# Three banks for the maxima's score products, the fourth for preparation and routing, in the causal layer of a two-layer transformer kernel

## The chip, the core and the metric

The kernel runs on one core of one Trainium2 chip. The metric is device time in microseconds for one execution. A core has TensorE (PE; the loading of its weights has rows of its own, PEld), VectorE (DVE), ScalarE (ACT), GpSimd (POOL) and SyncE (SP), which here only issues DMAs. The engines run their own programs and meet at semaphores. PE writes its results into PSUM, which has eight banks of 512 float32 per partition; DVE and ACT read them there.

## The reference, cut to what matters

The input is 16 batches of 512 tokens of width 128. Layer 1 ("decayed") is attention with a decay on the scores; layer 2 ("causal") is causal attention with rotary positions, then a mixture of 8 experts of which each token uses two.

```
x = x + layernorm(decayed_attention(layernorm(x)))      # 16 heads of 8, latent keys and values
h = u + causal_attention(rmsnorm(u, g1)) @ wo           # u = layernorm(x); 16 heads of 8
p = softmax(rmsnorm(h, g2) @ w_router); the two largest, rescaled to sum 1
x = x + layernorm(h + sum of the two experts, silu(gate) * up, down)
```

## The kernel before

The kernel does layer 1 over all 16 batches, then the attention and the routing of layer 2 over all 16 batches (in the same program, one batch after the other, without a break), then the experts. The change concerns the second of these three stretches.

A batch is worked in four groups g of four heads, a group in 16 steps u, written (g, u). The order on every engine is written out by hand: a function `body` for each engine runs over g and u, and says with `if (g, u) == ...` what else is issued at a step. Three batches overlap: b is attended, p = b+1 is prepared (norm, transposes, queries, keys, values), b-1 is finished and b-2 is routed to its experts. In a step of the causal layer PE issues

- `score_for_max`: a 512-column score product for the row maxima of unit u. DVE reduces it (line 967, `junk<-score...`, result in `maxima`) and counts `a_maxed`. PE may write a bank again when the product that stood in it is reduced: `a_bank` returns the bank and the length of the ring, and PE waits for `a_maxed` of the unit that many steps before.
- `score_minus_max`: the same scores, of a group two behind, with the maxima as extra rows, into the upper halves of two buffers `score_b`. ACT takes the exponential (line 709, `b_exped`); PE's product of step u waits for the exponential of step u-2.
- in steps 0, 4, 8 and 12 `sum_values`, eight small products (line 555), after POOL has masked the diagonal (line 1097).

Once a group, POOL splits the maxima (lines 1108 to 1117, `max_chain`), PE transposes them (line 580, `maxt_made`), ACT copies them out (line 719, `max_t`, `maxt_taken`), SP loads them into the rows of `near` (line 392), and the next group's step 0 needs them. ACT copies the sums at step 6 (line 700), PE transposes them at step 10 (line 589, `ot_made`), DVE divides (lines 1010 and 1015, `ot_taken`).

PSUM's eight banks are `score_a` (two), `score_b` (two buffers of two banks), `heads_sum` and `bank`. In the causal layer the ring of the maxima's products runs over four banks: both `score_a` and the lower halves of both `score_b`. All other products of PE go through the one `bank`, each after the reader of the one before is done (`take_bank`, a chain of semaphores). For a batch that is routed these are, in this order:

- group 0: maxima (step 6), `ht` transposes for routing (8, line 645), sums (10), router logits (12, line 652)
- group 1: transposes of the next batch (1, line 600), queries (4, line 605), maxima (6), rotated queries (8, line 609), sums (10), counts of tokens per expert (12, line 660; they end when DVE has numbered the tokens, line 916, `numbered`), keys (14, line 613)
- group 2: rotated keys (2, line 617), maxima (6), sums (10), output transposes (14)
- group 3: output projection (2, line 630), maxima (6), sums (10), values (14, line 636)

The next batch's keys then go through POOL (sum with the rotated part, line 1190; third term, line 1196), ACT (lines 755 and 759) and DVE (line 1046), are stored by SP (line 404), and loaded again as `near` (line 409), which step (0,0) of the next batch waits for. POOL also issues the eight scatters of a routed batch, at steps 3, 7, 11 and 15 of groups 2 and 3 (line 1135), in the same queue.

In what follows a batch of the causal layer is cut in two: its *first part* runs from PE's first product at (0,0) to the exponential of (1,15), its *second part* from there to the next batch's (0,0). Batches 2 to 14 of the causal layer are routed and followed by another one. Batch 1 routes nothing.

Of the kernel before, what the change touches and what calls it, by code (L numbers as in the profile page):

```python
# [16 lines left out]
P = 128  # L17
# [61 lines left out]
def max_tile(u):  # L79

    return u // HEADS_PER_GROUP, u % HEADS_PER_GROUP ^ 1

# [37 lines left out]
def attention_program(nc, t, decayed, sems, base, bounded=None):  # L120
# [43 lines left out]
    with ctx:  # L164
# [177 lines left out]
        logits = bank[:, 0:QT * EXPERTS].rearrange("p (t e) -> p t e", t=QT)  # L342
        place_ps, total_ps = logits, bank[:, QT * EXPERTS:(QT + 1) * EXPERTS]
# [139 lines left out]
        def _(pe):  # L483
# [78 lines left out]
            def body(b, par, ka, kp, kn):  # L562
                p, q = b + 1, b - 1

                free = [(v_taken, b + 1) if ka else (ot_taken, 4 * b - 3) if kp else (fold_taken, 4 if decayed else 0)]

                def take_bank(taken, value):
                    wait(pe, *free[0])
                    free[0] = (taken, value)

                for g in range(GROUPS):
                    now, before = finishing(b, g, par, ka, kp), flushed(b, g, par, ka, kp)
                    maxed = scored(b, g, par, ka, kp)
                    for u in range(UNITS):
                        if maxed and u == MAX_TURN_AT[maxed[3]]:
# [8 lines left out]
                        if u == 10 and before:  # L584
# [7 lines left out]
                        if (g, u) == TURN_AT.get(kn):  # L592
                            take_bank(xt_taken, p + 1)
# [5 lines left out]
                            for qt in range(QT):  # L599
                                last = nc.tensor.transpose(bank[:, P * qt:P * (qt + 1)], src[:, qt, :], ident[:, :])  # L600
                            last.then_inc(xt_made, 1)
                        if (g, u) == QUERIES_AT.get(kn):
                            take_bank(q_taken, p + 1)
                            pe.wait_ge(xt_taken, p + 1)
                            nc.tensor.matmul(bank[:, :], wq[kn][:, :], x_t[:, :], start=True, stop=True)\
                              .then_inc(q_made, 1)
                        if (g, u) == (1, 8) and kn == CAUSAL:
                            take_bank(qrot_taken, p - decayed + 1)
                            nc.tensor.matmul(bank[:, :], wq_rot[:, :, :].rearrange("p h d -> p (h d)"), x_t[:, :],
                                             start=True, stop=True).then_inc(qrot_made, 1)  # L610
                        if (g, u) == (1, 14) and kn:
                            take_bank(k_taken, p + 1)
                            nc.tensor.matmul(bank[:, :], wk[kn][:, :], x_t[:, :], start=True, stop=True)\
                              .then_inc(k_made, 1)
                        if (g, u) == (2, 2) and kn == CAUSAL:
                            take_bank(krot_taken, p - decayed + 1)
# [1538 lines left out]
```

## Time and profile before

| | us |
|---|---|
| runs | 2675.63, 2690.45, 2700.53 (median 2690.45) |
| profiled execution, its own time | 2696.98 |
| its span, first to last instruction | 2695.2 |
| PE busy / DVE busy / ACT busy / POOL busy | 2152.2 / 1808.3 / 1537.0 / 1246.0 |
| mean granted clock of PE, share of full speed | 0.874 |

The profile shows one execution. Busy times are unions over an engine's instructions. A row of the timeline gives start, duration, engine, line, operation, output and inputs, and in square brackets how long the engine stood idle before it and what ended that. The granted clock of TensorE has two levels here, 2.4 GHz (1.00) and 1.2 GHz (0.50); a mean of c over a stretch says that a share of 2(1-c) of it ran at the lower one.

### The profile page before, as it was taken

To read this page: it belongs to the slowest core of one execution; us is meant where nothing else is said; L and a number is where in the kernel's file an instruction comes from. 1 tells how busy PE (TensorE), PEld (TensorE's weight loads), DVE (VectorE), ACT (ScalarE), POOL (GpSimd) and SP (SyncE) were. 2 spreads that over 40 slices of the span, in tenths; PEclk is the share of its full clock that TensorE was granted. 3 is DMA by queue.
4 is the path that set the end of the run, shared out by engine and by line. 5 is a ranking of instruction groups with operands and counts; after the bars stand their busy time and mean duration, and the time that the engine had idled before them with its cause. 6 is when DMAs were issued, how large, how long until landed. Compare 5 with 4: busy or idle time off the path is not lost. (4 is left out here: it accounts for less than half of the span.)

```text
span 2695.2 us, 59972 instructions
## 1 busy us (share of the span) xinstructions
PE 2152.2 (80%) x15467; PEld 888.2 (33%) x15467; DVE 1808.3 (67%) x6242; ACT 1537.0 (57%) x2969; POOL 1246.0 (46%) x2065
## 2 busy tenths in 40 slices
PE   2788878887878888888888888888888886499980
PEld 0233323232323222332222222222222222388870
DVE  3787778787777777767666666666665662466647
ACT  1577777677777777766554454545444553244433
POOL 1354444454444444444444444444443443255557
PEclk9999999899999999998877777778777886699995
DMA  4444444444444434423323222223222221543216
GB/s 121 100 108 108 108 109 108 104 108 110 108 109 105 108 97 109 97 66 72 72 73 73 71 68 61 67 60 77 63 59 70 72 56 33 190 144 116 76 47 187
DMA packets 247281, 248.69 MB, mean 92 GB/s; under 512 B 22487, under 2 KB 217001, under 8 KB 246761
## 3 DMA queue, kind: packets, MB, share of 16 engines
q1 hardware_dynamic: 237832, 225.91, 32.8%
q0 software_dynamic: 9088, 18.89, 2.3%
q8 instruction: 114, 1.87, 0.3%
q14 instruction: 247, 2.02, 0.3%
HBM read 131.07 MB, written 115.20 MB: 91 GB/s over the span
## 5 line engine op out<-in xcount | busy, mean ns | idle before, releaser
L709 ACT ACTIVATE probs<-score_b 128x640 f32<-128x640 f32 (+4 forms) x2048 | 1119.0, 569 | 779.8 <-PE score_b L537 484.8
L967 DVE CUSTOM_DVE_ANT_0 junk<-score_a,decay 128x512 bf16<-128x512 f32 x1024 | 683.7, 686 | 241.6 <-PE score_a L514 206.0
L514 PE MATMUL score_a<-near 48*128 48x512 bf16 x1552 | 631.4, 420 | 210.9 <-DVE maxima L967 155.4
L555 PE MATMUL heads_sum<-probs,values 128*9 128x256 f32 (+3 forms) x6144 | 581.7, 485 | 0.1
L537 PE MATMUL score_b<-near 51*128 51x512 bf16 x1024 | 424.4, 459 | 46.9 <-ACT probs L709 42.3
L514 PEld LDWEIGHTS score_a<-near 48*128 48x128 bf16 x1552 | 146.6, 95 | 791.5 <-DVE maxima L967 568.8
L967 DVE CUSTOM_DVE_ANT_0 junk<-score_a,causal 128x128 bf16<-128x128 f32 (+3 forms) x528 | 255.1, 488 | 209.7 <-PE score_a L514 187.7
L1097 POOL TENSOR_SCALAR_AFFINE_SELECT probs<-probs 128x512 f32<-128x512 f32 x256 | 163.2, 637 | 451.6 <-ACT probs L709 451.3
L1090 POOL TENSOR_SCALAR_AFFINE_SELECT probs<-probs 128x512 f32<-128x512 f32 x256 | 176.7, 690 | 380.8 <-ACT probs L709 380.7
L967 DVE CUSTOM_DVE_ANT_0 junk<-score_b,causal 128x128 bf16<-128x128 f32 x496 | 236.8, 487 | 123.0 <-PE score_b L514 119.1
L531 PE MATMUL score_b<-near 51*128 51x128 bf16 (+3 forms) x1024 | 307.2, 309 | 1.9 <-DMA far<-split_terms 0.6
L533 PE MATMUL score_b<-far 51*128 51x512 bf16 (+3 forms) x1024 | 296.7, 304 | 0.0
L1790 POOL DMA_INDIRECT returned_rows<-y_out,rows x156 | 153.2, 982 | 153.4 <-DVE y_out L1697 116.1
L555 PEld LDWEIGHTS heads_sum<-probs,values 128*9 128x9 f32 x6144 | 119.9, 91 | 238.0 <-issue 221.9
L514 PE MATMUL score_b<-near 48*128 48x512 bf16 x496 | 183.8, 450 | 0.2 <-DVE maxima L967 0.2
L967 DVE DVE_READ_ACCUMULATOR2_ANT maxima<- 128x1 f32 x2048 | 168.9, 82 | 0.0
L1092 POOL TENSOR_SCALAR_AFFINE_SELECT probs<-probs 128x512 f32<-128x512 f32 x256 | 162.4, 635 | 0.0
L1522 ACT ACTIVATE gated<-gate_ps 128x512 f32<-128x512 f32 x117 | 69.7, 596 | 156.2 <-PE gate_ps L1452 155.1
L1135 POOL DMA_INDIRECT gathered_rows<-att_picked,att_target x120 | 128.8, 1073 | 31.7 <-issue 31.4
L537 PEld LDWEIGHTS score_b<-near 51*128 51x128 bf16 x1024 | 83.2, 96 | 179.3 <-ACT probs L709 145.3
L1196 POOL TENSOR_TENSOR parts<-scaled,parts 128x512 bf16<-128x512 f32 x96 | 111.0, 1156 | 31.9 <-ACT parts L759 31.0
L1464 PEld LDWEIGHTS down_ps<-w_down,hidden 128*128 128x128 f32 x936 | 110.3, 192 | 3.0
(245 smaller groups left out, 3055.1 us busy)
## 6 DMA issues: line engine op xcount, KB each, us to landing
near<-split_terms SPq DMA_DIRECT2D x128, 384.0 KB
split_terms<-parts SPq DMA_DIRECT2D x96, 384.0 KB
split_terms<-parts SPq DMA_DIRECT2D x96, 256.0 KB
far<-split_terms SPq DMA_DIRECT2D x256, 96.0 KB, 2.5
split_terms<-parts SPq DMA_DIRECT2D x96, 128.0 KB
rows<-gathered_rows SPq DMA_DIRECT2D x39, 264.0 KB, 2.7
x_in<-in_x SPq DMA_DIRECT2D x32, 256.0 KB, 3.1
rows<-returned_rows SPq DMA_DIRECT2D x32, 256.0 KB, 3.5
```

What stands on the lines that cost most here:

```text
L514: nc.tensor.matmul(ps[:, 0:keys], head_rows(par, Q_UP, h, TERM_ROWS)[:, P * qt:P * (qt + 1)], head_rows(par, K_DOWN, h, TERM_ROWS)[:, 0:ke ...
L531: nc.tensor.matmul(ps[:, SEQ - cut:SEQ], head_rows(par, K_DOWN, h, ROWS)[:, keys], head_rows(par, Q_UP, h, ROWS)[:, 0:cut], start=True, st ...
L533: nc.tensor.matmul(ps[:, SEQ:2 * SEQ - P * kt], head_rows(par, K_UP, h, ROWS)[:, keys], head_rows(par, Q_DOWN, h, ROWS)[:, P * kt:SEQ], st ...
L537: nc.tensor.matmul(ps[:, SEQ:2 * SEQ], head_rows(par, K_DOWN, h, ROWS)[:, keys], head_rows(par, Q_UP, h, ROWS)[:, :], start=True, stop=True)\
L555: last = nc.tensor.matmul(heads_sum[32 * j:32 * j + HD + 1, first:end], values[par][:, kt, HEADS_PER_GROUP * g + j, :], probs[:, slot, at: ...
L709: nc.scalar.activation(probs[:, u, 0:wide], score_b[u % 2][:, first:first + wide], ACT.Exp).then_inc(b_exped, 1)
L967: nc.vector.tensor_tensor_reduce(out=junk[:, u % 4, 0:keys], in0=ps[:, 0:keys], in1=table, scale=1.0, scalar=NEG, op0=op, op1=ALU.max, acc ...
L1090: nc.gpsimd.affine_select(out=low, in_=low, compare_op=ALU.is_ge, fill=0.0, base=0, pattern=[[0, HEADS_PER_GROUP], [-1, P]], channel_multi ...
L1092: nc.gpsimd.affine_select(out=high, in_=high, compare_op=ALU.is_ge, fill=0.0, base=-1, pattern=[[0, HEADS_PER_GROUP], [1, P]], channel_mul ...
L1097: nc.gpsimd.affine_select(out=diag, in_=diag, compare_op=ALU.is_ge, fill=0.0, base=0, pattern=[[0, HEADS_PER_GROUP], [1, P]], channel_mult ...
L1135: nc.gpsimd.indirect_dma_start(t["gathered"], bass.IndirectOffsetOnAxis(ap=target[par][:, k, qt:qt + 1], axis=0), picked[par][k][:, qt, :] ...
L1790: nc.gpsimd.indirect_dma_start(t["returned"], bass.IndirectOffsetOnAxis(ap=rows[i % 8][:, c, TOKEN_AT:TOKEN_AT + 1].bitcast(U32), axis=0), ...
```

## The change

In the causal layer the ring of the maxima's products has three banks (both `score_a` and the lower half of `score_b[0]`). The lower half of `score_b[1]` becomes a bank of its own, `prep_bank` and `route_bank`, for the preparation's and the routing's products; `bank` keeps the transposes of the maxima and of the sums, the output transposes and the output projection. Two chains of semaphores take the place of the one. Where 64 units don't divide by three, at (3,15) and (0,1), the ring is two long. The transposes of the maxima move from step 6 to step 8 on PE and ACT, those of the sums from 10 to 11 on PE and DVE, the counts from (1,12) to (1,11), the keys from (1,14) to (1,15), the rotated keys from (2,2) to (2,3) and POOL's sum of the keys from (2,3) to (2,4). A batch that follows the decayed layer keeps the old places.

```diff
+def max_turn(kind, kp):
+    return 8 if kp == CAUSAL else MAX_TURN_AT[kind]
...
+            i = UNITS * g + u
+            banks = score_a + [score_b[0][:, 0:SEQ]]
             if ka == DECAYED or (kp == DECAYED and g < 2):
                 return score_a[u % 2], 2
-            first = kp == DECAYED and g == 2 and u < 2
-            return (score_a + [s[:, 0:SEQ] for s in score_b])[u % 4], 2 if first else 4
+            if kp == DECAYED and i in (32, 33, 34):
+                return banks[(1, 0, 1)[i - 32]], (1, 3, 2)[i - 32]
+            if i in (0, 1, 2, 63):
+                return banks[(0, 1, 2, 1)[i % 60]], (4, 2, 4, 2)[i % 60]
+            return banks[i % 3], 3
+
+        route_bank = score_b[1][:, 0:SEQ]
+        prep_bank = route_bank
...
+                if kp == CAUSAL:
+                    free = [(ot_taken, 4 * b - 3)] + ([(v_taken, b + 1)] if ka else [])
+                prep = prepared_in(kp)
+                prep_free = route_free = [(v_taken, b + 1) if ka else (numbered, 4 * (b - 2 - decayed) - 2)]
+
+                def take(home, taken, value):
+                    for used in home:
+                        wait(pe, *used)
+                    home[:] = [(taken, value)]
...
+                def take_prep(taken, value):
+                    take(prep_free if kp == CAUSAL else free, taken, value)
...
-                        if maxed and u == MAX_TURN_AT[maxed[3]]:
+                        if maxed and u == max_turn(maxed[3], kp):
...
-                        if u == 10 and before:
+                        if u == (11 if kp == CAUSAL else 10) and before:
...
-                        if (g, u) == (1, 14) and kn:
-                            take_bank(k_taken, p + 1)
+                        if (g, u) == ((1, 15) if kp == CAUSAL else (1, 14)) and kn:
+                            take_prep(k_taken, p + 1)
...
-                            if (g, u) == (1, 12):
-                                take_bank(numbered, 4 * c + 2)
+                            if (g, u) == (1, 11):
+                                take(route_free, numbered, 4 * c + 2)
```

On PE, steps 6 to 8 of group 0 of a routed batch, before (`score_a0`, `score_a1` and the two `score_b` in rows of line 514 are the ring of four; line 580 turns the maxima, line 645 is the routing's transposes):

```order
L580 MATMUL bank<-ident_bf,max_parts 12x128 x4
L514 MATMUL score_b0<-near0 128x512
L537 MATMUL score_b0<-near1 128x512
L514 MATMUL score_b1<-near0 128x512
L537 MATMUL score_b1<-near1 128x512
L645 MATMUL bank<-ident,att_picked0_0 128x128 x4
L514 MATMUL score_a0<-near0 128x512
L537 MATMUL score_b0<-near1 128x512
L555 MATMUL heads_sum<-probs,values1 9x512 x4
```

and the same steps now (lines 530, 553, 571, 607 and 672 are the former 514, 537, 555, 580 and 645):

```order
L530 MATMUL score_a0<-near0 128x512
L553 MATMUL score_b0<-near1 128x512
L530 MATMUL score_a1<-near0 128x512
L553 MATMUL score_b1<-near1 128x512
L607 MATMUL bank<-ident_bf,max_parts 12x128 x4
L672 MATMUL score_b1<-ident,att_picked0_0 128x128 x4
L530 MATMUL score_b0<-near0 128x512
L553 MATMUL score_b0<-near1 128x512
L571 MATMUL heads_sum<-probs,values1 9x512 x4
```

The maxima's transposes stand two steps later, next to the routing's, which are in another bank, and the three banks of the ring follow each other in line 530.

On ACT, steps 6 to 9 of the same group, before (line 700 copies the sums, 719 the maxima, 735 the routing's transposes):

```order
L700 ACTIVATE heads_t<-heads_sum 128x512
L709 ACTIVATE probs<-score_b0 128x384
L719 ACTIVATE max_t1<-bank 12x512
L728 ACTIVATE att_picked0_1<-y,att_rms 128x128 x2
L709 ACTIVATE probs<-score_b1 128x384
L709 ACTIVATE probs<-score_b0 128x256
L735 ACTIVATE att_h_t<-bank,att_g2 128x512
L709 ACTIVATE probs<-score_b1 128x256
```

and now:

```order
L728 ACTIVATE heads_t<-heads_sum 128x512
L737 ACTIVATE probs<-score_b0 128x384
L756 ACTIVATE att_picked0_1<-y,att_rms 128x128 x2
L737 ACTIVATE probs<-score_b1 128x384
L737 ACTIVATE probs<-score_b0 128x256
L747 ACTIVATE max_t1<-bank 12x512
L763 ACTIVATE att_h_t<-score_b1,att_g2 128x512
L737 ACTIVATE probs<-score_b1 128x256
```

The copy of the maxima (now line 747) has moved behind the exponentials of steps 7 and 8.

On PE, steps (1,13) to (2,0), before (line 613 is the keys):

```order
L514 MATMUL score_a1<-near0 128x512
L537 MATMUL score_b1<-near1 128x512
L613 MATMUL bank<-x_t,wk_f 128x512
L514 MATMUL score_b0<-near0 128x512
L537 MATMUL score_b0<-near1 128x512
L514 MATMUL score_b1<-near0 128x512
L537 MATMUL score_b1<-near1 128x512
```

and now (line 640 is the keys):

```order
L530 MATMUL score_b0<-near0 128x512
L553 MATMUL score_b1<-near1 128x512
L530 MATMUL score_a0<-near0 128x512
L553 MATMUL score_b0<-near1 128x512
L640 MATMUL score_b1<-x_t,wk_f 128x512
L530 MATMUL score_a1<-near0 128x512
L553 MATMUL score_b1<-near1 128x512
```

One more pair of score products stands ahead of the keys.

## Rows read from the trace of the kernel before

**Rows 1.** Busy time by stretch: from:to, length, engines (instructions), granted clock, DMA share, GB/s

```profile
1213.50:1265.00 51.50, 45.82 (x321) 14.93 (x321) 39.36 (x171) 32.50 (x79) 23.25 (x47) 1.00 0.40 90
1265.00:2178.00 913.00, 768.24 (x4499) 244.25 (x4499) 587.38 (x2483) 455.02 (x1105) 420.42 (x713) 0.78 0.29 69
1966.30:2009.40 43.10, 36.16 (x182) 10.55 (x182) 25.24 (x109) 18.83 (x47) 12.28 (x23) 0.64 0.06 19
2009.40:2038.70 29.30, 26.78 (x166) 9.62 (x165) 19.79 (x83) 15.66 (x39) 19.58 (x32) 0.83 0.62 142
2111.20:2148.00 36.80, 28.75 (x186) 9.10 (x190) 24.35 (x107) 18.27 (x45) 12.59 (x23) 0.88 0.09 25
2148.00:2177.90 29.90, 24.81 (x166) 8.54 (x165) 21.02 (x87) 16.53 (x40) 21.34 (x34) 0.92 0.59 130
```

**Rows 2.** Groups of PE's instructions, 1265 to 2178 us: busy, mean ns | idle before, ended by

```profile
L537 PE MATMUL score_b<-near 51*128 51x512 bf16 x832 | 351.2, 464 | 39.2 <-ACT probs L709 35.9 <-DMA near<-max_t 1.3
...
L613 PE MATMUL bank<-x_t,wk_f 128*128 128x512 f32 x26 | 25.2, 1070 | 24.0 <-DVE expert_base L916 24.0
L580 PE MATMUL bank<-ident_bf,max_parts 128*12 128x128 bf16 x208 | 23.0, 242 | 14.3 <-DVE scaled L1027 9.2 <-POOL max_parts L1117 4.7
...
L609 PE MATMUL bank<-x_t,wq_rot 128*128 128x512 f32 x26 | 18.0, 779 | 10.8 <-ACT max_t L719 10.8
...
L652 PE MATMUL bank<-att_router,att_h_t 128*128 128x8 f32 x104 | 16.2, 282 | 16.8 <-DVE o L1015 16.8
...
L645 PE MATMUL bank<-ident,att_picked 128*128 128x128 f32 x52 | 12.4, 381 | 11.0 <-ACT max_t L719 11.0
...
L660 PE MATMUL bank<-att_chosen,att_earlier_bf 128*128 128x8 bf16 x52 | 5.3, 170 | 14.0 <-DVE o L1015 14.0
```

**Rows 3.** Timeline of SP: loads of `near` for batches 3 and 15

```profile
1320.98 1.87 SPq L409 DMA_DIRECT2D near<-split_terms  x4
...
2165.44 1.87 SPq L409 DMA_DIRECT2D near<-split_terms  x4
```

**Rows 4.** Timeline of POOL, batch 14, second part

```profile
2148.12 0.63 POOL L1097 TENSOR_SCALAR_AFFINE_SELECT probs<-probs 128x512 f32<-128x512 f32 x1 [6.57 <-ACT probs L709]
...
2156.66 1.28 POOL L1190 TENSOR_TENSOR scaled<-scaled 128x512 f32<-128x512 f32 x1
...
2158.69 1.50 POOL L1135 DMA_INDIRECT gathered_rows<-att_picked,att_target  x1 [0.17 <-issue]
2160.22 1.18 POOL L1196 TENSOR_TENSOR parts<-scaled,parts 128x512 bf16<-128x512 f32 x1
```

**Rows 5.** Timeline of SP, batch 14, second part

```profile
2155.81 1.49 SPq L392 DMA_DIRECT2D near<-max_t  x2
2161.49 1.58 SPq L404 DMA_DIRECT2D split_terms<-parts  x3
```

**Rows 6.** Timeline of ACT, batch 14, second part

```profile
2155.15 0.57 ACT L719 ACTIVATE max_t<-bank 12x512 bf16<-12x512 bf16 x1
...
2157.97 0.63 ACT L755 ACTIVATE parts<-scaled 128x512 bf16<-128x512 f32 x1 [1.88 <-POOL scaled L1190]
...
2159.36 0.63 ACT L759 ACTIVATE parts<-scaled 128x512 bf16<-128x512 f32 x1 [0.21 <-DVE scaled L1046]
```

**Rows 7.** Timeline of PE, batch 14: keys, a late product of group 3, and batch 15's first

```profile
2142.85 0.39 PE L514 MATMUL score_a<-near 48*128 48x512 bf16 x1
...
2145.10 1.29 PE L613 MATMUL bank<-x_t,wk_f 128*128 128x512 f32 x2 [1.86 <-DVE expert_base L916]
...
2171.76 0.38 PE L514 MATMUL score_a<-near 48*128 48x512 bf16 x1
...
2177.88 0.37 PE L514 MATMUL score_a<-near 48*128 48x512 bf16 x1 [2.57 <-DMA near<-split_terms]
```

**Rows 8.** Timeline of DVE, batch 14: steps (1,13) and (3,9)

```profile
2143.43 0.69 DVE L967 CUSTOM_DVE_ANT_0 junk<-score_a,causal 128x512 bf16<-128x512 f32 x1 [0.30 <-PE score_a L514]
...
2144.04 0.69 DVE L1046 TENSOR_TENSOR scaled<-scaled,parts 128x512 f32<-128x512 f32 x1
...
2144.89 0.16 DVE L916 TENSOR_TENSOR expert_base<-expert_base,bank 128x8 f32<-128x8 f32 x1
...
2171.46 0.08 DVE L967 DVE_READ_ACCUMULATOR2_ANT maxima<- 128x1 f32 x1
```

**Rows 9.** Groups of PE's instructions in the decayed layer, 110 to 1150 us

```profile
L514 PE MATMUL score_a<-near 48*128 48x512 bf16 x966 | 363.0, 393 | 165.2 <-DVE maxima L967 142.7 <-issue 18.7 <-DMA near<-split_terms 1.0
```

More of the change, by code:

```diff
@@ L341, in attention_program @@
         scattered = [sem(f"att_scattered{i}") for i in range(2)]
-        logits = bank[:, 0:QT * EXPERTS].rearrange("p (t e) -> p t e", t=QT)
-        place_ps, total_ps = logits, bank[:, QT * EXPERTS:(QT + 1) * EXPERTS]
+        logits = route_bank[:, 0:QT * EXPERTS].rearrange("p (t e) -> p t e", t=QT)
+        place_ps, total_ps = logits, route_bank[:, QT * EXPERTS:(QT + 1) * EXPERTS]
         def routed(b, kp):
@@ L565, in body @@
                 free = [(v_taken, b + 1) if ka else (ot_taken, 4 * b - 3) if kp else (fold_taken, 4 if decayed else 0)]
+                if kp == CAUSAL:
[6 more added lines that the diff above has]
+                    home[:] = [(taken, value)]
                 def take_bank(taken, value):
-                    wait(pe, *free[0])
-                    free[0] = (taken, value)
+                    take(free, taken, value)
+                def take_prep(taken, value):
+                    take(prep_free if kp == CAUSAL else free, taken, value)
                 for g in range(GROUPS):
@@ L599, in body @@
                             for qt in range(QT):
[L600 removed]
+                                last = nc.tensor.transpose(prep[:, P * qt:P * (qt + 1)], src[:, qt, :], ident[:, :])
                             last.then_inc(xt_made, 1)
                         if (g, u) == QUERIES_AT.get(kn):
[L603 removed]
+                            take_prep(q_taken, p + 1)
@@ L604, in body @@
                             pe.wait_ge(xt_taken, p + 1)
-                            nc.tensor.matmul(bank[:, :], wq[kn][:, :], x_t[:, :], start=True, stop=True)\
+                            nc.tensor.matmul(prep[:, :], wq[kn][:, :], x_t[:, :], start=True, stop=True)\
                               .then_inc(q_made, 1)
                         if (g, u) == (1, 8) and kn == CAUSAL:
-                            take_bank(qrot_taken, p - decayed + 1)
-                            nc.tensor.matmul(bank[:, :], wq_rot[:, :, :].rearrange("p h d -> p (h d)"), x_t[:, :],
+                            take_prep(qrot_taken, p - decayed + 1)
@@ L614, in body @@
                               .then_inc(k_made, 1)
-                        if (g, u) == (2, 2) and kn == CAUSAL:
-                            take_bank(krot_taken, p - decayed + 1)
-                            nc.tensor.matmul(bank[:, :], wk_rot[:, :, :].rearrange("p h d -> p (h d)"), x_t[:, :],
+                        if (g, u) == ((2, 3) if kp == CAUSAL else (2, 2)) and kn == CAUSAL:
+                            take_prep(krot_taken, p - decayed + 1)
+                            nc.tensor.matmul(prep[:, :], wk_rot[:, :, :].rearrange("p h d -> p (h d)"), x_t[:, :],
@@ L641, in body @@
                             if (g, u) == (0, 8):
-                                take_bank(ht_taken, c + 1)
+                                take(route_free, ht_taken, c + 1)
                                 pe.wait_ge(picked0, c + 1)
                                 for qt in range(QT):
-                                    last = nc.tensor.transpose(bank[:, P * qt:P * (qt + 1)], picked[par][0][:, qt, 0:D],
+                                    last = nc.tensor.transpose(route_bank[:, P * qt:P * (qt + 1)], picked[par][0][:, qt, 0:D],
                                                                ident[:, :])
@@ L734, in body @@
                                 wait(act, logits_made, c)
-                                nc.scalar.activation(h_t[:, :], bank[:, :], ACT.Copy, scale=g2[:, 0:1]).then_inc(ht_taken, 1)
+                                nc.scalar.activation(h_t[:, :], route_bank[:, :], ACT.Copy, scale=g2[:, 0:1]).then_inc(ht_taken, 1)
                             if (g, u) == (0, 15):
@@ L1004, in body @@
                                 last.then_inc(xn_ready, 1)
-                        if u == 10 and before:
+                        if u == (11 if kp == CAUSAL else 10) and before:
                             s = GROUPS * before[0] + before[1]
@@ L1187, in body @@
                               .then_inc(scaled_ready, 1)
-                        if (g, u) == (2, 3) and kn == CAUSAL:
+                        if (g, u) == ((2, 4) if kp == CAUSAL else (2, 3)) and kn == CAUSAL:
                             wait_apart(pool, pool_passed, krot_taken, p - decayed + 1)
```

43 lines of the change are left out of this document (24 added, 19 removed).

## The prediction

> **What bounds the kernel now.** I read the causal layer first by stretch [rows 1]. Over batches 2 to 14 PE is busy 768.24 of 913 us, more than any other engine, but at a mean clock of 0.78, so 44% of this time ran at 1.2 GHz. The load of `near` is issued 13 times from 1320.98 to 2165.44 [rows 3], so a batch takes 844.46/12 = 70.4 us. Batch 1, which routes nothing, takes 51.5 us, at full clock throughout. Nearly 19 us a batch thus go with the routing, far more than its few small products can cost.
>
> A batch has two parts of different kinds. The second takes 29.3 us in batch 12 at clock 0.83 and 29.9 us in batch 14 at 0.92 [rows 1]: the clock does not matter, because a chain beside PE sets it. In batch 14 POOL's mask of (1,15) starts at 2148.12, the scatters stand in POOL's queue ahead of the two key instructions, the last key term starts at 2160.22 [rows 4], SP stores it at 2161.49 [rows 5], the load follows at 2165.44 [rows 3] and PE, which has waited 2.57 us for it, goes on at 2177.88 [rows 7]. What makes PE faster there only lengthens its wait. The first part takes 43.1 us in batch 12 at clock 0.64 and 36.8 us in batch 14 at 0.88; here PE is in front, with its stalls. On average it is 70.4 less the mean 29.6 of the two second parts, 40.8 us.
>
> The stalls of PE that belong to the one `bank` [rows 2]: maxima transposes behind queries and POOL, 14.3 us; routing transposes behind the copy of the maxima, 11.0; rotated queries behind the same copy, 10.8; router logits behind the division of the sums, 16.8; counts behind the same, 14.0. Together 66.9 us, or 5.1 us a batch over 13. All lie in the first part. The keys' 24.0 us, 1.8 a batch, is another kind: DVE has to number the tokens first, and the numbering reads what the counts wrote.
>
> **The change, part by part.** No instruction is added or left out, and no duration changes; all is in waits.
>
> *The first part's clock.* Between batches 12 and 14 the first part falls by 6.3 us, and its time at 1.2 GHz from 0.72 x 43.1 = 31.0 us to 0.24 x 36.8 = 8.8 us: 0.284 us lost for each us at 1.2 GHz. Drawn to none, the first part would be 34.3 us with all its stalls, and the mean of 40.8 corresponds to 22.9 us at 1.2 GHz. This line through two batches is an estimate.
>
> *Stalls that go.* The logits and counts no longer follow the sums' transposes, and the routing transposes and rotated queries no longer follow the maxima's copy: the other bank was last read by the values or by DVE's work on the queries, steps earlier. The maxima at step 8 find POOL's split done and nobody in their bank since the last group's division. That is -5.1 us a batch. The step after is a new question: the sums' transposes at 11 wait for the copy of the maxima, which ACT now makes after the exponential of step 8. PE has the eight sum products of step 8 and two pairs of score products in between, ACT one exponential and a copy of 0.57 us [rows 6], so I cost it at nothing; without that cover it would be the 0.57 us.
>
> *The keys.* In batch 14 PE's product of step 13 starts at 2142.85 and the keys at 2145.10 [rows 7]; DVE fills that time with the maximum (from 2143.43), the subtraction (2144.04) and the numbering, whose last instruction ends at 2145.05 [rows 8]. The keys now have one more pair of products ahead of them, which PE needs anyway, but DVE's chain is as long. The gain lies between nothing (DVE was held up by the same late counts and comes no earlier) and all of 1.8; one pair of products is some 0.4 us at full clock, and I take -0.4.
>
> *The shorter ring.* PE may be two products ahead of DVE instead of three. The rows of before show no stall on DVE's maxima in line 537 or 514 of this layer, so the lower end is nothing. The nearest upper end is the decayed layer, with a ring of two and the longest form of the maximum in all units: 142.7 us [rows 9] in 966/64 = 15.1 batches, 9.5 us a batch. In group 3 of batch 14, at full clock and without stalls, the product at (3,12) starts at 2171.76 [rows 7], and the maximum that a ring of three would make it wait for, that of (3,9), ends at 2171.46 + 0.08 [rows 8]: 0.22 us to spare. So I take a value near the lower end, 1.0 us a batch, the two places where the ring is two long included. A further 0.7 us I put in for score products that wait for the exponentials more often once PE is less held up elsewhere; that wait costs 35.9 us, 2.8 a batch, now [rows 2], which with nothing is its other end.
>
> *The second part.* Moving the keys by a step doesn't lengthen it: POOL's sum of the keys starts right behind a scatter. But the copy of the maxima of group 2 now stands between ACT's two key copies (2157.97 and 2159.36), where it used to be ahead of them [rows 6], and its two loads (1.49 us of SP, at 2155.81) move towards the store at 2161.49 [rows 5]. Bounds: nothing, if POOL's scatter until 2160.19 [rows 4] covers it, and 0.57 + 1.49 = 2.1 us a batch if neither is covered. I take +0.5.
>
> *Sum.* A first part at full clock: 34.3 - 5.1 - 0.4 + 1.0 + 0.7 = 30.5 us. How long it runs at 1.2 GHz lies between the 8.8 us of batch 14, which had all its stalls, and the mean of 22.9. The wait for `near` at the batch's start stays, the keys' wait mostly, the five between them go; I take 14 us, which adds 4.0: 34.5 us, 6.3 less than now. With the second part -5.8 us a batch, 13 times: -75. Batch 15 loses most of the same stalls (-4) and batch 1 those without routing (-1): -80 us. The decayed layer and the experts are untouched. 2696.98 - 80 = 2617 us against the profiled execution; this lies 6.5 us above the median of the runs, so the forecast is **2610 us**, 3.0% less.
>
> **The rivals.** *The clock stays as it is.* Then the first part is 30.5 + 0.284 x 22.9 = 37.0 us, 3.3 us less than now net of the second part, 43 + 4 = 47 us in all: 2643 us. For it: it needs little to fall, as the wait for `near` and the wait for the keys, either near 2 us, remain. Against it: batch 1 had `near` behind it too and stayed at 1.00. The Trainium skill, "TensorE: Matmul & The Clock Gate", section "A second HAM failure mode: psum-queue depth-cycling", describes a kernel that goes through its PSUM banks in a cycle, idles briefly and often, and so swings between the two clocks; a narrower cycle speaks for this rival, though group 3 shows full clock with the 0.22 us to spare.
>
> *The second part takes some of it back.* With 2.1 us in place of 0.5 the gain is 4.2 a batch, 55 + 5 = 60 us: 2630 us. For it: SP, ACT and POOL are all in that chain in order; against it: the gap of 5.7 us between SP's loads and its store.
>
> *The ring of three costs what the ring of two costs in the decayed layer.* Place: PE's product for the maxima, above all in steps 12 to 15, where the maximum takes 0.69 us, and behind DVE's extra work in group 1. Price: 9.5 instead of 1.0 us, in 15 batches. The batch then gains nothing: -5.8 + 8.5 = +2.7, 13 times, +35; batches 1 and 15 +12: 2738 us, 1.8% slower. It decides from 6.8 us a batch, some 0.1 us for each of the 64 products. Against it: the maxima take 0.4 to 0.7 us here for three of the four row blocks and the sums' products give DVE time in every fourth step.
>
> That the change doesn't do what it says is excluded by the order: the rows named stand in the other bank and at the new steps.
>
> **How the numbers follow.** Forecast 0.56, clock as it is 0.20, second part 0.13, ring 0.10, anything else 0.01. The lower end: 6 us at 1.2 GHz, the keys' wait all gone, the ring 0.3 and nothing for the second part make 34.3 - 5.1 - 1.8 + 0.3 + 0.7 + 1.7 = 30.1, -10.7 a batch, -145 us: 2545, of which I keep 2550 as the range's end. The upper end: clock as it is, the ring 2 and the second part 1, 34.3 - 5.1 - 0.4 + 2.0 + 0.7 + 6.5 = 38.0, -1.8 a batch, -27 us with the other batches: 2663, and with the ring's milder cases 2670. About 1%, 27 us, is what a measurement of this kernel can tell from no change. Faster by more than that: the forecast, three quarters of the clock's case and 0.08 of the second part's, 0.79; within it 0.14, with a third of the ring's case; slower 0.07.
>
> **What the profile would show.** If right: the idle times ahead of logits, counts, routing transposes, rotated queries and maxima transposes are near nothing; the keys' stays above 1 us; a batch from load of `near` to load of `near` takes 64 to 65 us with a second part of 29 to 31; the clock over the same batches is above 0.80; PE's idle time by DVE's maxima in the causal layer is under 1.5 us a batch. Wrong would be: idle time of the products for the maxima by DVE in the place of what went (ring), a first part above 37 us with the stalls gone (clock), or a load of `near` more than 19 us behind POOL's mask of (1,15), against 17.3 now (second part).

## The result

The changed kernel takes 2568.06 us (median of 4 runs, 2563.71 to 2573.02); the kernel before took 2691.59 on the same chip. The ratio is 0.9548 [0.9499, 0.9596]. The forecast was 2610, range 2550 to 2670. The profiled execution took 2568.94 us, span 2567.1, mean clock 0.912 (before 0.874).

Line numbers have moved: maxima's products L530, score minus maximum L553, sums L571, maxima transposes L607, rotated queries L636, keys L640, routing transposes L672, logits L679, counts L687.

The first fence shows the changed kernel by stretch, columns as in [rows 1]: batches 2 to 14; the first parts of batches 3 and 12; the second part of batch 12; group 1 of batch 12; batch 15 and the causal layer's end.

```profile
1270.40:2063.40 793.00, 697.27 (x4499) 235.88 (x4499) 584.60 (x2483) 453.99 (x1105) 417.95 (x714) 0.88 0.34 79
1328.30:1357.50 29.20, 25.56 (x184) 8.88 (x182) 25.05 (x109) 18.84 (x48) 12.88 (x24) 0.99 0.12 37
1879.80:1911.80 32.00, 28.57 (x186) 9.35 (x190) 24.18 (x105) 18.39 (x45) 11.61 (x23) 0.86 0.10 28
1911.80:1940.40 28.60, 24.73 (x167) 8.62 (x165) 20.75 (x87) 16.52 (x40) 20.52 (x34) 0.91 0.62 137
1894.50:1911.30 16.80, 13.94 (x98) 4.42 (x98) 14.66 (x60) 8.97 (x21) 5.28 (x10) 0.96 0.12 33
2063.40:2142.10 78.70, 71.07 (x484) 23.24 (x484) 43.63 (x197) 47.89 (x121) 33.86 (x66) 0.83 0.07 21
```

Group 1 of batch 12, and batch 15 with the layer's end, in the kernel before:

```profile
1983.40:2008.60 25.20, 21.26 (x98) 5.49 (x96) 13.85 (x62) 8.64 (x22) 5.21 (x10) 0.57 0.08 22
2177.90:2269.90 92.00, 80.45 (x484) 25.29 (x484) 44.45 (x197) 48.05 (x121) 33.16 (x66) 0.70 0.06 18
```

The routed batches fell from 912.9 us (70.2 each) to 793.0 (61.0): 119.9 of the span's 128.1 us. Batch 2 starts 5.4 us later than before, and from batch 15 to the program's end it is 517.3 - 503.7 = 13.6 us less, 13.3 of them by the last rows of the two fences. The same 4499 PE instructions are busy for 697 us in place of 768 [rows 1]: that is the clock. It shows most in group 1 of a batch, whose 98 products now run at 0.96 in place of 0.57.

PE's groups in these batches, columns as in [rows 2]:

```profile
L553 PE MATMUL score_b<-near 51*128 51x512 bf16 x833 | 326.0, 428 | 39.9 <-ACT probs L737 36.3 <-DMA near<-max_t 2.8
L530 PE MATMUL score_a<-near 48*128 48x512 bf16 x560 | 223.4, 427 | 22.7 <-DMA near<-split_terms 14.2 <-DVE maxima L996 5.5 <-ACT probs L737 2.3
...
L607 PE MATMUL bank<-ident_bf,max_parts 128*12 128x128 bf16 x208 | 22.6, 239 | 0.0
L640 PE MATMUL score_b<-x_t,wk_f 128*128 128x512 f32 x26 | 17.2, 748 | 29.8 <-DVE expert_base L944 29.8
...
L636 PE MATMUL score_b<-x_t,wq_rot 128*128 128x512 f32 x26 | 14.6, 644 | 0.0
...
L672 PE MATMUL score_b<-ident,att_picked 128*128 128x128 f32 x52 | 14.1, 424 | 0.0
L679 PE MATMUL score_b<-att_router,att_h_t 128*128 128x8 f32 x104 | 13.8, 259 | 0.0
...
L687 PE MATMUL score_b<-att_chosen,att_earlier_bf 128*128 128x8 bf16 x52 | 5.1, 167 | 0.0
```

All five waits named in [rows 2] are 0.0. The keys' wait is the exception: 29.8 us, where it was 24.0. The load of `near` is now waited for a little longer, 14.2 us (L530); the kernel before has 11.9:

```profile
L514 PE MATMUL score_a<-near 48*128 48x512 bf16 x417 | 195.5, 469 | 11.9 <-DMA near<-split_terms 11.9
```

Batch 13's keys, PE then DVE, answer to [rows 7, 8]:

```profile
1970.03 0.38 PE L530 MATMUL score_a<-near 48*128 48x512 bf16 x1
1972.55 1.12 PE L640 MATMUL score_b<-x_t,wk_f 128*128 128x512 f32 x2 [2.15 <-DVE expert_base L944]
```

```profile
1970.20 0.69 DVE L996 CUSTOM_DVE_ANT_0 junk<-score_a,causal 128x512 bf16<-128x512 f32 x1
...
1970.91 0.66 DVE L996 CUSTOM_DVE_ANT_0 junk<-score_b,causal 128x512 bf16<-128x512 f32 x1
...
1971.49 0.69 DVE L1075 TENSOR_TENSOR scaled<-scaled,parts 128x512 f32<-128x512 f32 x1
...
1972.34 0.15 DVE L944 TENSOR_TENSOR expert_base<-expert_base,score_b 128x8 f32<-128x8 f32 x1
```

PE is there some 2 us ahead of DVE: two maxima and the subtraction stand in DVE's queue ahead of the numbering, which reads the bank that the keys want.

The second part of batch 13, by engine, answers to [rows 4 to 7]:

```profile
1981.37 1.27 POOL L1219 TENSOR_TENSOR scaled<-scaled 128x512 f32<-128x512 f32 x1
...
1983.39 1.50 POOL L1164 DMA_INDIRECT gathered_rows<-att_picked,att_target  x1 [0.17 <-issue]
1985.02 1.15 POOL L1225 TENSOR_TENSOR parts<-scaled,parts 128x512 bf16<-128x512 f32 x1
```

```profile
1982.68 0.63 ACT L783 ACTIVATE parts<-scaled 128x512 bf16<-128x512 f32 x1 [2.79 <-POOL scaled L1219]
```

```profile
1986.26 1.58 SPq L420 DMA_DIRECT2D split_terms<-parts  x3
1990.20 1.88 SPq L425 DMA_DIRECT2D near<-split_terms  x4
```

```profile
1983.63 0.39 PE L553 MATMUL score_b<-near 51*128 51x512 bf16 x1 [2.17 <-ACT probs L737]
...
2002.64 0.39 PE L530 MATMUL score_a<-near 48*128 48x512 bf16 x1 [0.99 <-DMA near<-split_terms]
```

It is the chain of before: key sum, a scatter, third key term, store, load. PE now loses 2.17 us in it to a late exponential, which stands in ACT's queue behind a key copy (L783) that waits for POOL's key sum.

### The profile page after: what moved, and what is told of

It is laid out like the page before. It is cut to its first block and busy times, and to the rows that moved or that the text cites. A ratio compares the mean times of both kernels' runs of the same rounds, so it can differ in the third digit from the quotient of the medians.

```text
span 2567.1 us, 59990 instructions
## 1 busy us (share of the span) xinstructions
PE 2081.8 (81%) x15467; PEld 881.0 (34%) x15467; DVE 1803.4 (70%) x6242; ACT 1534.7 (60%) x2969; POOL 1243.9 (48%) x2065
## 3 DMA queue, kind: packets, MB, share of 16 engines
q1 hardware_dynamic: 237832, 225.91, 34.5%
## 5 line engine op out<-in xcount | busy, mean ns | idle before, releaser
L530 PE MATMUL score_a<-near 48*128 48x512 bf16 x1723 | 669.0, 411 | 222.1 <-DVE maxima L996 166.5
L571 PE MATMUL heads_sum<-probs,values 128*9 128x256 f32 (+3 forms) x6144 | 557.9, 468 | 0.5 <-POOL probs L1126 0.5
L996 DVE CUSTOM_DVE_ANT_0 junk<-score_a,causal 128x256 bf16<-128x256 f32 (+3 forms) x699 | 332.7, 484 | 145.0 <-PE score_a L530 118.4
L553 PE MATMUL score_b<-near 51*128 51x512 bf16 x1024 | 396.0, 427 | 45.2 <-ACT probs L737 41.1
L530 PEld LDWEIGHTS score_a<-near 48*128 48x128 bf16 x1723 | 157.2, 95 | 775.5 <-DVE maxima L996 615.6
L571 PEld LDWEIGHTS heads_sum<-probs,values 128*9 128x9 f32 x6144 | 119.4, 91 | 240.4 <-issue 218.5
L996 DVE CUSTOM_DVE_ANT_0 junk<-score_b,causal 128x384 bf16<-128x384 f32 (+3 forms) x325 | 158.6, 488 | 60.2 <-PE score_b L530 57.6
L530 PE MATMUL score_b<-near 48*128 48x512 bf16 x325 | 137.8, 424 | 0.4 <-DVE maxima L996 0.3
L553 PEld LDWEIGHTS score_b<-near 51*128 51x128 bf16 x1024 | 82.7, 95 | 151.5 <-ACT probs L737 123.2
```

The lines of the kernel that those rows point to most:

```text
L530: nc.tensor.matmul(ps[:, 0:keys], head_rows(par, Q_UP, h, TERM_ROWS)[:, P * qt:P * (qt + 1)], head_rows(par, K_DOWN, h, TERM_ROWS)[:, 0:ke ...
L553: nc.tensor.matmul(ps[:, SEQ:2 * SEQ], head_rows(par, K_DOWN, h, ROWS)[:, keys], head_rows(par, Q_UP, h, ROWS)[:, :], start=True, stop=True)\
L571: last = nc.tensor.matmul(heads_sum[32 * j:32 * j + HD + 1, first:end], values[par][:, kt, HEADS_PER_GROUP * g + j, :], probs[:, slot, at: ...
L996: nc.vector.tensor_tensor_reduce(out=junk[:, u % 4, 0:keys], in0=ps[:, 0:keys], in1=table, scale=1.0, scalar=NEG, op0=op, op1=ALU.max, acc ...
```

## The experiments

*Before* ran beside them on the same chip: 2698.5 us for runs 1 to 4, 2687.2 for 5 to 8, 2693.94 for 9 to 12; each ratio is to the one beside it. "Batches" is batches 2 to 14 of the profiled execution, by stretch; half-clock time is that at 1.2 GHz, the mean of a batch, worked out from the clock's records of that one execution.

| kernel | median us | ratio to before [95%] | batches us | clock in them | half-clock us: batch | in group 0 | in group 1 |
|---|---|---|---|---|---|---|---|
| before | 2691.59 | 1 | 912.9 | 0.78 | 31.0 | 10.2 | 10.0 |
| changed | 2568.06 | 0.9548 [0.9499, 0.9596] | 793.0 | 0.88 | 14.7 | 9.2 | 0.6 |
| 1 steps only | 2692.87 | 0.998 [0.995, 1.001] | 909.7 | 0.75 | 35.2 | 10.5 | 8.7 |
| 2 banks only | 2575.2 | 0.9572 [0.9523, 0.9621] | 792.6 | 0.87 | 15.5 | 4.7 | 1.1 |
| 3 ring only | 2715.19 | 1.0062 [1.0032, 1.0092] | 921.3 | 0.76 | 33.9 | 10.2 | 8.9 |
| 4 keys in `bank` | 2532.92 | 0.9388 [0.9341, 0.9436] | 763.1 | 0.90 | 11.3 | 7.1 | 0.0 |
| 5 key sum first | 2570.05 | 0.955 [0.9501, 0.96] | 799.8 | 0.87 | 16.6 | 11.0 | 0.8 |
| 6 useless products | 2552.45 | 0.9482 [0.9432, 0.9532] | 790.8 | 0.91 | 10.8 | 3.9 | 0.9 |
| 7 = 4 + 5 | 2541.73 | 0.9448 [0.94, 0.9497] | 766.3 | 0.90 | 12.3 | 10.9 | 0.0 |
| 8 = 4 + 5 + 6 | 2526.39 | 0.9407 [0.9354, 0.946] | 752.6 | 0.93 | 7.6 | 7.1 | 0.0 |
| 9 = 4 + 6 | 2525.4 | 0.9387 [0.9354, 0.942] | 771.1 | 0.92 | 9.7 | 4.4 | 0.0 |
| 10 = 7 + late scatters | 2517.89 | 0.9368 [0.9336, 0.94] | 741.1 | 0.92 | 9.5 | 3.9 | 0.0 |
| 11 = 10 + 6 | 2527.67 | 0.9409 [0.9369, 0.945] | 760.1 | 0.91 | 10.0 | 2.4 | 0.0 |
| 12 before + 6 | 2699.16 | 1.0022 [0.9993, 1.0052] | 923.1 | 0.79 | 29.9 | 8.0 | 9.3 |

**1, steps only.** The kernel before with maxima transposes at 8, and routing transposes and rotated queries a step later.

```diff
-                        if maxed and u == MAX_TURN_AT[maxed[3]]:
+                        if maxed and u == (8 if kp == CAUSAL else MAX_TURN_AT[maxed[3]]):
...
-                        if (g, u) == (1, 8) and kn == CAUSAL:
+                        if (g, u) == ((1, 9) if kp == CAUSAL else (1, 8)) and kn == CAUSAL:
...
-                            if (g, u) == (0, 8):
+                            if (g, u) == (0, 9):
```

> The kernel before with its one bank and its ring of four, and only the maxima's transposes at step 8 (PE and ACT); the routing transposes and the rotated queries have to follow the copy in the one bank and so stand at step 9. Theory A (the five waits went because the second chain is separate): the waits of logits and counts for the division stay, those for the maxima's copy come back a step later, so the time stays within 1.5% of before, 2650 to 2730 us. Theory B (the gain comes from the maxima's later step, which spreads ACT's copies and hides POOL's split): most of the 123 us are there, at or below 2620 us.

No difference. PE's groups in its trace:

```profile
L589 PE MATMUL bank<-ident,heads_t 128*128 128x128 f32 x208 | 41.9, 335 | 18.4 <-ACT max_t L719 7.6 <-DVE scaled L935 6.0 <-ACT att_h_t L735 4.6
...
L580 PE MATMUL bank<-ident_bf,max_parts 128*12 128x128 bf16 x208 | 24.7, 255 | 0.0
```

The maxima transposes wait no longer, and the routing transposes and rotated queries only 1.9 us in place of 21.8, which the expectation had not foreseen; but the sums' transposes behind them in the one `bank` now wait 18.4 us (before 1.8). The waits of logits and counts, 16.8 and 14.0 us, stand as they were. So about half of the 36 us comes back in the next user of the bank. The rest doesn't show in the time either: over batches 2 to 14 PE idles 38 us less than before and is busy 35 us longer (803.2 us for the same instructions, clock 0.75). Why the clock is lower in this run, above all in group 2 (14.7 us at 1.2 GHz a batch, before 9.2), was not found out.

**2, banks only.** The changed kernel with its banks and ring, and all steps as before.

```diff
-    return 8 if kp == CAUSAL else MAX_TURN_AT[kind]
+    return MAX_TURN_AT[kind]
```

and likewise sums' transposes at 10, keys at (1,14), rotated keys at (2,2), counts at (1,12).

> The changed kernel's three and one banks, with every step as before (maxima 6, sums 10, keys (1,14), rotated keys (2,2), counts (1,12)). Theory A: the waits for logits, counts, routing transposes and rotated queries are all gone, only the maxima's wait for POOL (4.7 us in 13 batches) is back and the keys' wait is some 0.4 us a batch longer: 2570 to 2600 us. Theory B: above 2630 us.

The banks, with the ring that goes with them, give what the whole change gives; the intervals overlap almost wholly. Of the five waits 5.5 us are left.

**3, ring only.** The kernel before with the changed kernel's ring of three; the fourth bank stays unused.

```diff
...
-            return (score_a + [s[:, 0:SEQ] for s in score_b])[u % 4], 2 if first else 4
...
+            return banks[i % 3], 3
```

> The kernel before with its one chain through the one bank, and only the maxima's ring cut to three banks (the lower half of score_b[1] is left unused). Theory A: the changed kernel's PE waits 5.5 us for DVE's maxima in 13 batches, so the cut alone costs 0 to 15 us: 2685 to 2710 us. The rival (a ring of three costs like the decayed layer's ring of two, and the change won in spite of it): 2780 to 2830 us.

0.6% slower, 17 us. PE's products for the maxima hardly show it as a wait:

```profile
L518 PE MATMUL score_a<-near 48*128 48x512 bf16 x560 | 252.1, 478 | 10.5 <-DMA near<-split_terms 6.5 <-DVE maxima L971 1.9 <-issue 0.6
```

1.9 us (and 1.1 in the third bank) go to DVE's maxima. The half-clock time is 2.9 us a batch more; but run 1 had 4.2 more without being slower, so how the ring costs its 17 us stays open.

**4, keys in `bank`.** The changed kernel with the keys' product back in `bank`.

```diff
-                            take_prep(k_taken, p + 1)
-                            nc.tensor.matmul(prep[:, :], wk[kn][:, :], x_t[:, :], start=True, stop=True)\
+                            take(free, k_taken, p + 1)
+                            nc.tensor.matmul(bank[:, :], wk[kn][:, :], x_t[:, :], start=True, stop=True)\
```

> The changed kernel with the keys' product in `bank` instead of the preparation's bank, so that it waits for the sums' division at step 11 and no longer for DVE's numbering. Theory C (the keys' wait of 29.8 us in 13 batches is a wait for the shared bank, and its end brings the wait and part of the clock's time back): 2515 to 2545 us. Theory D (DVE is the bound of group 1, the wait only moves to the maxima's ring of three or to the rotated keys): 2560 to 2575 us.

```profile
L530 PE MATMUL score_a<-near 48*128 48x512 bf16 x559 | 217.7, 414 | 32.1 <-DVE maxima L996 16.8 <-DMA near<-split_terms 11.4 <-ACT probs L737 1.5
...
L640 PE MATMUL bank<-x_t,wk_f 128*128 128x512 f32 x26 | 14.6, 645 | 0.0
```

The keys' wait was the shared bank's. A batch falls by (793.0 - 763.1)/13 = 2.3 us, the 29.8 us divided by 13. That the two agree so well is in part chance: 16.8 us of waits for DVE's maxima appear, the ring's price now that PE is further ahead, and the half-clock time falls by 3.4 us a batch.

**5, key sum first.** The changed kernel with POOL's key sum ahead of the scatter at (2,3).

```diff
+                        if (g, u) == (2, 3) and kn == CAUSAL and kp == CAUSAL:
+                            wait_apart(pool, pool_passed, krot_taken, p - decayed + 1)
+                            nc.gpsimd.tensor_tensor(scaled[:, 1, :], scaled[:, 1, :], scaled[:, 3, :], ALU.add)\
+                              .then_inc(scaled_ready, 1)
                         if routed(b, kp) and g > 1 and u % 4 == 3:
```

> The changed kernel, with one line moved on GpSimd: the key sum at step (2,3) of a causal batch is issued ahead of the scatter of that step and not behind it. Theory D (the second part of a batch is set by the chain key sum on GpSimd, key copy on ScalarE, the near load, and ScalarE's exponentials stand behind the key copy's wait): the wait of the score products for the exponential at (2,9) and (2,10), some 2.2 us a batch, goes, and the second parts shorten from 28.4 us by 1.5 to 2.5 us, 20 to 35 us in all: 2535 to 2550 us, ratio to the changed kernel .987 to .992. Rival (TensorE's own work bounds the second part, or the near load comes no earlier): the wait moves elsewhere, 2560 to 2575 us.

Nothing gained: theory D falls in this form. The wait for the exponentials sinks to 5.1 us, and PE stands at the load of `near` instead:

```profile
L553 PE MATMUL score_b<-near 51*128 51x512 bf16 x832 | 322.7, 430 | 6.7 <-ACT probs L737 5.1 <-DMA near<-max_t 0.4
L530 PE MATMUL score_a<-near 48*128 48x512 bf16 x560 | 225.3, 431 | 68.3 <-DMA near<-split_terms 60.4 <-DVE maxima L996 4.8 <-ACT probs L737 2.3
```

The load came no sooner, for POOL's third term still stood behind a scatter:

```profile
1987.12 0.98 POOL L1164 DMA_INDIRECT gathered_rows<-att_picked,att_target  x1 [0.17 <-ACT probs L737]
1988.12 1.18 POOL L1229 TENSOR_TENSOR parts<-scaled,parts 128x512 bf16<-128x512 f32 x1
```

**6, useless products.** The changed kernel with added work:

```diff
+                        if (g, u) == (0, 0) and ka and routed(b, kp):
+                            pe.wait_ge(ot_taken, 4 * b - 3)
+                            for _ in range(2):
+                                nc.tensor.matmul(bank[:, :], ident[:, :], causal[:, :], start=True, stop=True)
```

> The changed kernel with two useless fp32 products of 512 columns added at step (0,0) of each routed causal batch, ahead of the maxima's product that waits for the near load; they go into the single bank and nobody reads them. Theory E (the half-clock time left in a batch, about 10 us in the first part, comes from TensorE idling at the near load's wait): with the engine busy there, most of it goes, 10 us at 1.2 GHz are worth about .28 each, 2.8 us a batch less some 1 us of added work: 15 to 25 us faster, 2543 to 2553 us, mean clock above .93. Rival (the clock falls for another reason, or the waits there are too short to matter): the added work only costs, 1.7 us a batch less what hides in the wait (1.1): 2570 to 2590 us, clock about .91.

17.6 us below run 5 on the same chip, which stands for the changed kernel here (0.955 beside 0.9548). That is as expected, but not where it was expected. Group 0's half-clock time falls from 9.2 to 3.9 us and the first part from 32.7 to 31.1; the added 2 us lie at the end of the second part, which grows from 28.3 to 29.7. The routed batches so gain 0.2 us each; 2.9 us of the profiled run's 12.9 lie ahead of batch 2, where the kernels don't differ, 2.2 in the batches and 7.8 behind the start of batch 15, 5.3 of these up to the layer's last exponential (batch 15 begins with useless products too). That idling at the load brings the clock of group 0 down in the changed kernel is shown; that filling it pays in batches 2 to 14 is not.

**7, 8: the edits together.**

> The keys' product in the single bank (the run before it) and the key sum ahead of the scatter, together. If the two act in different parts of a batch (keys in the first, the key sum in the second) they add: 2533 less 20 to 35, so 2498 to 2513 us. If the key sum is worth nothing (the rival of the run with the key sum alone), 2528 to 2540 us. If with the keys' wait gone DVE's maxima have become the bound (17.5 us of waits for them in that kernel's trace, 5.5 us in the changed kernel's), less than half of the sum: 2515 to 2528 us.

> All three edits: keys' product in the single bank, key sum ahead of the scatter, and the two useless products at (0,0). If Theory E holds beside the others, 10 to 20 us below the kernel with the first two, 2480 to 2500 us, and clock above .94; if the useless products only cost, 5 to 20 us above it.

Run 7 is no better than run 4 (key sum first gives nothing here either; 54.3 us of waiting for the load of `near`); in run 8 that wait is 22.3 us, and the time is 15 us below run 7, as much as expected, though not at the 2480 to 2500 us hoped for.

**9, keys in `bank` and useless products.**

> The keys' product in the single bank together with the two useless products at (0,0), the key sum in its old place. If the two gains add (each of them was measured alone: .9388 and .9482 of before, where the changed kernel stands at .9548): .9388 times .9482/.9548, .932 of before, some 2510 to 2520 us on a chip where before takes 2695. If the clock gives the useless products nothing more once the keys' wait is gone: .939 to .944.

The gains don't add: 0.9387 beside run 4's 0.9388. (The batches in the table are those of its slowest execution, 2541.42 us.)

**10, late scatters.** Run 7 with the third key term ahead of the mask at (2,7) and the first scatter moved to (2,7), behind that mask.

```diff
+                        if (g, u) == (2, 7) and kn == CAUSAL and kp == CAUSAL:
+                            wait_apart(pool, pool_passed, part1_ready, tensors_before(p, kn) + 2)
+                            nc.gpsimd.tensor_tensor(parts[:, 1, 2, :], scaled[:, 1, :], parts[:, 1, 1, :],
+                                                    ALU.subtract).then_inc(part2_ready, 1)
-                        if routed(b, kp) and g > 1 and u % 4 == 3:
+                        if routed(b, kp) and g > 1 and u % 4 == 3 and (g, u) != (2, 3):
+                            if (g, u) == (2, 7):
+                                scatter(b - 2 - decayed, par, 0)
```

> As the kernel with the keys' product in the single bank and the key sum ahead of the scatter, and besides the third key term on GpSimd ahead of the mask at (2,7), with the scatters of (2,3) and (2,7) issued behind that mask. Theory D' (the second part is set by third term, store, near load; the sum alone gained nothing since the third term stayed behind the second scatter): the third term comes some 2.7 us sooner, so do the store and the near load; of the 54 us for which TensorE waited for the near load some 25 to 35 go, ratio to before .932 to .938. Rival (the near load is not released by the store of the third term but by something later on its queue): no change, .943 to .947.

```profile
L530 PE MATMUL score_a<-near 48*128 48x512 bf16 x560 | 216.2, 411 | 22.5 <-DVE maxima L996 17.9 <-ACT probs L737 1.1 <-issue 0.7
L571 PE MATMUL heads_sum<-probs,values 128*9 128x384 f32 (+3 forms) x1664 | 164.2, 469 | 28.3 <-POOL probs L1126 28.1
```

```profile
1875.83 1.15 POOL L1182 TENSOR_TENSOR parts<-scaled,parts 128x512 bf16<-128x512 f32 x1 [2.47 <-ACT parts L787]
```

```profile
1880.96 1.94 SPq L425 DMA_DIRECT2D near<-split_terms  x4
```

The load is issued 13.2 us behind the exponential of (1,15), in place of 15.2 to 16.1 in most batches of run 7, and PE's wait for it (54.3 us there) is gone: D' holds. The batches gain 766.3 - 741.1 = 25.2 us, about half of it; the rest is paid back: the sums now wait 28.1 us for masks that stand behind the bunched scatters. At 0.9368 this is the lowest ratio, with runs 4 and 9 inside its interval; all three beat both kernels.

**11, 12: useless products without a wait to hide in, and in the kernel before.**

> The kernel before this one and the two useless products at (0,0). If D' holds and the clock is held up as in the changed kernel: 12 to 16 us below it, .926 to .932 of before. If the near wait has become too short for the useless products to hide in: equal or up to 10 us slower than the kernel before this one.

> The kernel before, untouched but for the two useless products at (0,0) of each routed causal batch, in the single bank, read by nobody. Theory F (the half-clock time by which before exceeds the changed kernel, 23 against some 14 us a batch, comes from the five waits and not from the near wait): the useless products give what they gave in the changed kernel, 16 us, or less: ratio to before .992 to 1.000, the clock at most .89. Rival (the near wait alone sets the clock in both kernels and the changed kernel only happened to wait less): half-clock time falls to the changed kernel's, .975 to .985 of before, clock above .90.

Run 11 is 10 us above run 10, though the intervals overlap: with no wait at the load the useless products give nothing and probably cost. In run 12, PE's groups in batches 2 to 14:

```profile
L514 PE MATMUL score_a<-near 48*128 48x512 bf16 x417 | 194.1, 465 | 0.0
...
L669 PE MATMUL bank<-causal,ident 128*128 128x512 f32 x55 | 27.2, 617 | 8.7 <-ACT values L769 8.7
```

The wait at the load is gone, the five waits stand (63.6 us: 17.1, 14.0, 11.9, 10.7, 9.9), and the clock is 0.79. But this is a weak test of theory F: the useless products (L669) go through the one `bank` and wait 8.7 us there for the copy of the values, where the wait at the load had been 11.9. Most of the idling at (0,0) only moved. Other rows speak for F: the changed kernel waits longer at the load than the kernel before (14.2 and 11.9 us), and in runs 5 and 7, with 60.4 and 54.3 us of that wait, the half-clock time is 11.0 and 10.9 us in group 0, but 0.8 and 0.0 in group 1. So a longer wait at the load is no reason for the lower clock of group 1 in the kernel before.

## Why the prediction was right, and where not

**Sign and mechanism held.** The five waits, 66.9 us, are gone, and runs 1 to 3 show that the second bank removed them: later steps alone (1) and the ring alone (3) don't make the kernel faster, the banks with the old steps (2) do. The clock rose with it: in group 1 the half-clock time is 8.7 to 10.0 us a batch in all four kernels that keep waits in the one `bank` (before, 1, 3, 12) and 0.0 to 1.1 in all others. That the short waits there bring the clock down is an inference from this; which of them does was not taken apart, and run 1, with less idling and a lower clock than before, shows that their sum doesn't decide.

**The sum was too small**: 61.0 us a batch where 64 to 65 were forecast, -9.2 for -5.8; 123.5 us in all for 80. What was undersized is the clock: by the rows of batches 2 to 14 PE's busy time fell by 5.5 us a batch (768.24 to 697.27 us), where the sum had 2.5 for the clock (22.9 to 14 us at 0.284), and its idle time by 3.8, where all the other terms make 3.3. Of the signs named beforehand, the time of a batch and that of the second part (28.3 us for 29 to 31) missed. By its terms:

- *The second part*, +0.5: it fell from the 29.6 of the forecast's two batches to a mean of 28.3, -1.3. This failed most, 1.8 us, 0.5 of it by the choice of the two (the mean of all 13 was 29.1). The copy of the maxima between the key copies did no harm: from POOL's mask of (2,3) to the load of `near` a batch takes 12.1 us in both kernels. The step that failed is that the clock does not matter there because a chain beside PE sets the time. PE's pace sets where the chain begins, as batch 14 of the kernel before and batch 13 now show:

```profile
2149.47 2.07 PE L617 MATMUL bank<-x_t,wk_rot 128*128 128x512 f32 x2
...
2153.40 0.64 POOL L1097 TENSOR_SCALAR_AFFINE_SELECT probs<-probs 128x512 f32<-128x512 f32 x1 [1.67 <-ACT probs L709]
```

```profile
1975.54 1.12 PE L644 MATMUL score_b<-x_t,wk_rot 128*128 128x512 f32 x2
...
1978.09 0.64 POOL L1126 TENSOR_SCALAR_AFFINE_SELECT probs<-probs 128x512 f32<-128x512 f32 x1
```

Before, POOL's mask of (2,3) waits 1.67 us for an exponential whose product PE made late; now it doesn't wait. From the exponential of (1,15) to this mask the kernel before takes 4.0 to 4.2 us in the four batches with at most 0.2 us of it at 1.2 GHz, and 5.5 to 5.7 us in the seven with more than 5 us. The mean was 5.10 us and is now 4.25, and that is the 0.8 us by which the mean second part fell. In run 2 it is 5.0, and the second part 28.9.

- *The exponentials*, +0.7: 35.9 became 36.3 us, nothing a batch; but in the first part, where the sum put them, they fell from 14.0 to 7.0 us, -0.5 a batch, and rose in the second from 21.9 to 29.3. 1.2 us.
- *The ring*, +1.0: waits for DVE's maxima are 5.5 us, 0.4 a batch. 0.6 us. Alone it costs 17 us (run 3), about the size of the term, but not as waits for DVE's maxima.
- *Half-clock time in the first part*, 14 us: 10.1 in the mean. 1.1 us at the forecast's 0.284. By the rows above (2 x (1 - clock) x length: 0.6 us in batch 3, 9.0 in batch 12) a us at 1.2 GHz cost (32.0 - 29.2)/(9.0 - 0.6) = 0.33.
- *The keys*, -0.4: wrong in sign, +5.8/13 = +0.45, 0.85 us the other way. DVE's chain was as long as ever and PE came sooner, since nothing else held it. The bound "nothing" left out that a wait for another engine grows when one's own work shrinks. That the keys would still wait more than 1 us held (2.3).

In the first part the terms make 0.6 + 1.2 + 1.1 - 0.85 = 2.05 us, where 34.5 - 32.7 = 1.8 were missing; a wait needn't lengthen a batch by its own length, so they can't be expected to agree more closely. Beyond the batches, batch 15 with the layer's end gave 13 us where 4 were forecast: before it ran at 0.70, now at 0.83; the forecast counted its waits and not its clock. Batch 1 gave nothing: it took 52.7 us at 0.94, where it had been 51.5 at 1.00.

**The rivals.** The clock did not stay as it was. The Trainium skill, "TensorE: Matmul & The Clock Gate", section "A second HAM failure mode: psum-queue depth-cycling", tells of short idling between groups of products while PSUM banks are cycled. The trace agrees in that short idling and the lower clock go together in group 1 (the five waits were 0.8 to 1.3 us a batch each, three of them in group 1). A narrower ring did not bring the clock down here: the changed kernel has it at 0.88 for 0.78, and run 3, with the ring alone, at 0.76, where run 1 with the old ring has 0.75. The second part took nothing back, and the ring cost a sixth of what its rival needed (run 3: 17 us in some 15 batches, 1.1 us each, where 6.8 decide).

## What to carry to other kernels

Where several engines' readers share one PSUM bank, moving a product to a later step hands part of its wait to the next user (run 1); a second bank removes it, and the price of a ring one bank shorter is small while the reader keeps up. Then see who shares the new bank: one product moved back gave some 1.7% more (0.9388 after 0.9548). A stretch that ends in a wait for a chain is not free of the clock: look which engine lets the chain begin. Before costing a chain at an engine's queue, look what stands ahead of its last link, not only of its first (runs 5 and 10).

## What was not expected of the hardware

Two useless products of 0.62 us a piece (four pieces in all) ahead of a wait cut the half-clock time of the group behind it from 9.2 to 3.9 us a batch, and still gave almost nothing in those batches: the first part gained 1.6 us, the second lost 1.4. The same 98 instructions of group 1 in batch 12 kept PE busy for 21.26 us at a clock of 0.57 and 13.94 us at 0.96.
